# Counting gathered tiles in order, and two node stages with two sets of buffers, in a graph network kernel

## What was changed

SyncE waits for the tiles of each pass in order and bumps one semaphore per pass, `s_arr[k]`, once for each. A new table row holds, for every fourth step, the number of the tile that the fourth of these steps reads, plus one; TensorE loads eight of these per round of 32 steps and waits for `s_arr[k]` to reach it, once in four steps. GpSimd's wait before reuse of a semaphore goes to `s_arr[k]` and comes beside its wait for a free slot. In the third layer's pass ScalarE, which scales the rows, bumps `s_arr` itself. The loads of edge attributes and of the table `q_flat` move from SyncE's queue to ScalarE's. `N0` and `N3` get two of `HG`, `aT`, `HS` and of each PSUM bank, each wait points two groups back, and the stages of VectorE and ScalarE lie more groups apart.

```diff
-ROW_B, ROW_SLOT = 0, 32
+ROW_B, ROW_SLOT, ROW_TILE = 0, 32, 64
+QUAD = 4
...
+
+        aT2 = [aT, gate[:, 6 * BANK:7 * BANK]]
+        HG2 = [HG, gate[:, 3 * BANK:4 * BANK].rearrange("p (j d) -> p j d", j=GN)]
+        HS2 = [HS, gate[:, 4 * BANK:5 * BANK].rearrange("p (j d) -> p j d", j=GN)]
...
+        s_hs = [sem("s_hs0"), sem("s_hs1")]
...
-        s_gs = sem("s_gs")
+        s_arr = [sem(f"s_arr{k}") for k in range(3 + LAYERS)]
...
-            "hst": (1, 1, 1, 1, 1, 1, 1),
+            "hst": (1, 0, 1, 1, 1, 1, 0),
...
-            z_dram = a["edge_attr_64_n2"].rearrange("(p c) d -> p c d", p=EW_P)
-            e_dram = a["edge_attr_64"].rearrange("(p c) d -> p c d", p=EW_P)
-
-            def ew_load(c, q):
-                at = bass.ds(c * EW_C, EW_C)
-                sp.dma_start(za[:, q, 0, :, :], z_dram[:, at, :]).then_inc(s_ewl[q], 16)
-                sp.dma_start(za[:, q, 1, :, :], e_dram[:, at, :]).then_inc(s_ewl[q], 16)
-
-            for q in range(2):
-                ew_load(q, q)
-            with sp.Fori(0, EW_CHUNKS // 2 - 1) as i:
-                for q in range(2):
-                    sp.wait_ge(s_ewc, 2 * i + q + 1)
-                    ew_load(2 * i + 2 + q, q)
-            sp.wait_ge(s_ewc, EW_CHUNKS)
-            sp.dma_start(ew_flat[0:E].rearrange("(p c) -> p c", p=EW_P), ew_t).then_inc(s_ews, 16)
+            def arrivals(k, tiles):
+
+                def one(r, u):
+                    sp.wait_ge(s_g[u], 16 * (k * uses(u) + r + 1))
+                    sp.sem_inc(s_arr[k], 1)
+
+                with sp.Fori(0, FEED) as r:
+                    for u in range(RD):
+                        one(r, u)
+                for u in range(tiles - FEED * RD):
+                    one(FEED, u)
 
...
-            h_store(N0, lambda i: HS[:], s_a6, b("a6", N0))
...
-            sp.wait_ge(s_qrdy, 1)
-            sp.dma_start(q_flat.rearrange("(b p h) -> p b h", p=TB, h=BLK), Q).then_inc(s_qst, 16)
-            sp.wait_ge(s_qst, 16)
-            q_of = q_flat.rearrange("(j c) -> j c", c=PB * BLK)
-
-            def q_load(j, q):
-                sp.dma_start(Qb[:, q, :], q_of[bass.ds(j, 1), :].broadcast_to((P, PB * BLK))) \
-                    .then_inc(s_qld[q], 16)
-
-            for j in range(PLACES):
-                if j >= 2:
-                    sp.wait_ge(s_pl, j - 1)
-                q_load(j, j % 2)
+            arrivals(PASS_L0, ET)
+
+            for i in range(NG):
+                sp.wait_ge(s_a6, b("a6", N0) + i + 1)
+                sp.dma_start(rows_of[:, i * GN:(i + 1) * GN, :], HS2[i % 2][:, :, :]).then_inc(s_hs[i % 2], 16)
 
             for l in range(LAYERS - 1):
+                arrivals(PASS_L1 + l, ET)
                 h_store(G0 + l, lambda i: HS[:], s_a6, b("a6", G0 + l))
+            arrivals(PASS_L1 + LAYERS - 1, ET)
...
             h_store(N2, lambda i: group(HN, i), s_hg, b("ln", N2))
+            arrivals(PASS_L3, T3)
...
                 for t in range(t0, t1):
+                    if t % 4 == 0 and t >= RD:
+                        pool.wait_ge(s_arr[k], t + 4 - RD)
                     if t % 4 == 0 and t + 3 >= RING:
                         pool.wait_ge(s_mm, k * S + t + 3 - RING + BLK)
-                    elif t % 4 == 0 and t >= RD:
-                        pool.wait_ge(s_mm, k * S + t + 4 - RD)
                     gather(G[:, t % RING, 0:D], table, ix[:, t:t + 1]).then_inc(s_g[t % RD], 16)
...
             def one_round(k, r, n, extra=None, steps=RD):
-                slots = b_i if k != PASS_L3 else b3_i
-                tiles = ET if k != PASS_L3 else T3
+                lists = b_i if k != PASS_L3 else b3_i
                 _, at_g = nc.values_load_multi_w_load_instructions(
-                    slots[ROW_SLOT:ROW_SLOT + 1, bass.ds(r * RD, steps)], engines=[mybir.EngineType.PE],
+                    lists[ROW_SLOT:ROW_SLOT + 1, bass.ds(r * RD, steps)], engines=[mybir.EngineType.PE],
                     min_val=0, max_val=RING - 1,
                     skip_runtime_bounds_check_because="a slot is a tile's number modulo RING")
+                _, upto = nc.values_load_multi_w_load_instructions(
+                    lists[ROW_TILE:ROW_TILE + 1, bass.ds(r * (RD // QUAD), steps // QUAD)],
+                    engines=[mybir.EngineType.PE], min_val=1, max_val=T3)
                 for u in range(steps):
                     s = r * RD + u
-
-                    if not (isinstance(s, int) and s >= tiles):
-                        if k == PASS_L2:
-                            pe.wait_ge(s_gs, s + 1)
-                        else:
-                            pe.wait_ge(s_g[u], 16 * (k * uses(u) + r + 1))
+                    if u % QUAD == 0:
+
+                        pe.wait_ge(s_arr[k], upto[u // QUAD])
                     pe.wait_ge(s_add, k * S + s + 1)
                     pe.wait_ge(s_m, k * S + s + 1)
...
 
             def n0_in(i):
                 pe.wait_ge(s_hg, b("ln", N0) + i + 1)
-                pe.wait_ge(s_a2, b("a2", N0) + i)
-                turn(4, lambda j: HG[:, j, :], s_a1)
+                if i >= 2:
+                    pe.wait_ge(s_a2, b("a2", N0) + i - 1)
+                turn(4 + 2 * (i % 2), lambda j: HG2[i % 2][:, j, :], s_a1)
 
             def n0_mm(i):
                 pe.wait_ge(s_a2, b("a2", N0) + i + 1)
-                pe.wait_ge(s_a10, b("a10", N0) + i)
-                mm(bank(0), w_node[:], aT).then_inc(s_a3, 1)
+                if i >= 2:
+                    pe.wait_ge(s_a10, b("a10", N0) + i - 1)
+                mm(bank(i % 2), w_node[:], aT2[i % 2]).then_inc(s_a3, 1)
 
             def n0_back(i):
                 pe.wait_ge(s_a4, b("a4", N0) + i + 1)
-                pe.wait_ge(s_a6, b("a6", N0) + i)
-                turn(5, new_h, s_a5)
+                if i >= 2:
+                    pe.wait_ge(s_a6, b("a6", N0) + i - 1)
+                turn(5 + 2 * (i % 2), new_h, s_a5)
 
             unrolled([(0, n0_in), (1, n0_mm), (2, n0_back)])
...
@@ -937,14 +940,16 @@
 
             def n3_in(i):
                 pe.wait_ge(s_a8, b("a8", N3) + i + 1)
-                pe.wait_ge(s_a2, b("a2", N3) + i)
-                turn(4, lambda j: HG[:, j, :], s_a1)
+                if i >= 2:
+                    pe.wait_ge(s_a2, b("a2", N3) + i - 1)
+                turn(4 + 2 * (i % 2), lambda j: HG2[i % 2][:, j, :], s_a1)
 
             def n3_mm(i):
                 pe.wait_ge(s_a2, b("a2", N3) + i + 1)
-                pe.wait_ge(s_a6, b("a6", N3) + i)
+                if i >= 2:
+                    pe.wait_ge(s_a6, b("a6", N3) + i - 1)
                 for j in range(GN):
-                    last = mm(ps[:, 0, j * D:(j + 1) * D], aT[:, j * P:(j + 1) * P], w3T[:])
+                    last = mm(ps[:, i % 2, j * D:(j + 1) * D], aT2[i % 2][:, j * P:(j + 1) * P], w3T[:])
                 last.then_inc(s_a3, 1)
 
             unrolled([(0, n3_in), (1, n3_mm)])
...
+                at = slice(ROW_TILE, ROW_TILE + 32)
+                link(V.scalar_tensor_tensor(tau[at, 0:steps], to_bb[at, :], -1.0, srow[at, 0:steps],
+                                            ALU.mult, ALU.add))
+                link(V.tensor_scalar(to_b[at, 0:steps // QUAD], tau[at, QUAD - 1:steps:QUAD], 1.0, None, ALU.add))
...
+            def n0_rows(i):
+                dve.wait_ge(s_a5, b("a5", N0) + i + 1)
+                if i >= 2:
+                    dve.wait_ge(s_hs[i % 2], 16 * (i // 2))
+                V.tensor_copy(flat(HS2[i % 2]), bank(5 + 2 * (i % 2))).then_inc(s_a6, 1)
...
-            unrolled([(0, lambda i: norm_step(N0, i)), (2, rows_copy(N0))])
+            unrolled([(0, lambda i: norm_step(N0, i)), (4, n0_rows)])
...
             def n3_y(i):
-                dve.wait_ge(s_a1, b("a1", N3) + i)
+                if i >= 2:
+                    dve.wait_ge(s_a1, b("a1", N3) + i - 1)
                 for j in range(GN):
                     at = bass.ds(i * GN + j, 1)
-                    ins = V.scalar_tensor_tensor(HG[:, j, :], acc3[:, at, 0:D].rearrange("p t d -> p (t d)"),
+                    ins = V.scalar_tensor_tensor(HG2[i % 2][:, j, :], acc3[:, at, 0:D].rearrange("p t d -> p (t d)"),
                                                  inv_s[:, at], HN[:, at, :].rearrange("p t d -> p (t d)"),
                                                  ALU.mult, ALU.add)
                 ins.then_inc(s_a8, 1)
...
             def n3_out(i):
                 first.turn(i, 1)
                 dve.wait_ge(s_a3, b("a3", N3) + i + 1)
-                dve.wait_ge(s_hst, 16 * (stores(N3) + i))
+                dve.wait_ge(s_hs[i % 2], 16 * (N0_STORES[i % 2] + i // 2))
+                to = HS2[i % 2]
                 for j in range(GN):
-                    ins = V.tensor_tensor(HS[:, j, :], ps[:, 0, j * D:(j + 1) * D], b3[:], ALU.add)
+                    ins = V.tensor_tensor(to[:, j, :], ps[:, i % 2, j * D:(j + 1) * D], b3[:], ALU.add)
                 first(ins)
-                V.tensor_tensor(flat(HS), flat(HS), xg(i), ALU.add).then_inc(s_a6, 1)
-
```

(78 more changed lines are left out.)

## What the kernel has to compute

```python
def _L0_gnn_ref(feat, src, dst, edge_weight, eps):
    neigh = segment_sum(feat[src] * edge_weight[:, None], dst)
    return (1.0 + eps) * feat + neigh

def _L1_gnn_ref(x, edge_index, edge_attr, z, W_node, b_node, conv_weight, ...):
    h = relu(x @ W_node + b_node)
    edge_weight = sum(z * edge_attr, axis=1)
    for i in range(3):
        m = h @ conv_weight[i]
        agg = segment_sum(edge_weight[:, None] * m[src], dst)
        h = _gru_cell(agg, h, ...)
    return h

def _L2_gnn_ref(...):          # alphas: from edge attributes; srcs_dense: 16 products of a node row
    srcs = alphas[rels] * srcs_dense[rels, src]
    return relu(zeros.at[dst].add(srcs).at[dst].add((vfts @ update)[dst]))

def _L3_gnn_ref(x, edge_index, W, b):       # row, col = edge_index
    agg = segment_sum(x[col], row) / maximum(deg, 1.0)[:, None]
    return (x + agg) @ W.T + b

for layer in (L0, L1, L2, L3):
    h = relu(layernorm(x))
    x = x + layer(h, ...)
```

## The kernel as it stood

| | |
|---|---|
| time, median of 3 runs | 7019.04 us (7014.34 to 7019.46) |
| time of the profiled execution | 7035.17 us |
| its span | 7033.4 us |
| PE busy | 4620.0 us (66%) |
| DVE busy | 3857.3 us (55%) |
| ACT busy | 891.5 us (13%) |
| POOL busy | 4861.6 us (69%) |
| L577 POOL, 3928 + 784 indirect loads | 3796.4 + 750.9 us busy |
| chain that ended last | POOL 41%, issue 18%, PE 17%, DMA 16%, DVE 6% |

### Its profile

How to read it: one execution, slowest core, us unless ns; L and a number is a source line. 1 busy time by engine, 2 the same in 40 slices (tenths; PEclk the granted TensorE clock), 3 DMA queues, 4 the chain that set the end, 5 groups by cost and what they waited for, 6 DMA issues and landing times.

```text
span 7033.4 us, 79990 instructions
## 1 busy us (share of the span) xinstructions
PE 4620.0 (66%) x13602; PEld 3088.8 (44%) x13603; DVE 3857.3 (55%) x12642; ACT 891.5 (13%) x2184; POOL 4861.6 (69%) x5075
## 2 busy tenths in 40 slices
PE   4555554666666877777877776697655665666665
PEld 3333333443434555555555554433333334333334
DVE  6666664666666655555666664444444445333334
ACT  1000002000000211111311110043323332000000
POOL 6777771777775477777677777565777774777773
PEclk5555555555555655555855555697555555555555
DMA  4333331222222111111111111144111111111111
GB/s 134 100 101 101 100 103 39 70 72 73 72 72 52 50 52 52 53 52 51 36 51 53 52 52 53 32 185 152 52 48 52 52 52 46 53 53 52 53 53 40
DMA packets 261964, 469.33 MB, mean 67 GB/s; under 512 B 91761, under 2 KB 166994, under 8 KB 255459
## 3 DMA queue, kind: packets, MB, share of 16 engines
q0 software_dynamic: 158800, 311.43, 16.4%
q1 hardware_dynamic: 96395, 152.51, 6.4%
q10 hardware_dynamic: 6536, 2.81, 0.2%
HBM read 389.97 MB, written 78.45 MB: 67 GB/s over the span
## 4 chain that ended last, share of the span: by engine, by line
POOL 41%; issue 18%; PE 17%; DMA 16%; DVE 6%; DVEq 1%; ACT 1%; ACTq 0%; POOLq 0%; SPq 0%
POOL G L577 41%; PE ps L671 15%; DMA G<-h_rows,ix_src 15%; PE ps L731 1%; DVE M L1091 1%; DVE HNA L1111 1%; DVE X L1111 1%; DVEq L1100 0%; DMA t_rows<-G 0%; DVEq L1111 0%; DVE gate L1136 0%; DVE sorting L1263 0%; DVE pos_f L1264 0%; DVE sorting L1261 0%; DVE bst L1041 0%
## 5 line engine op out<-in xcount | busy, mean ns | idle before, releaser
L671 PE MATMUL ps<-G,M 128*128 x10000 | 3676.1, 483 | 2143.7 <-DMA G<-h_rows,ix_src 1182.1
L577 POOL DMA_INDIRECT G<-h_rows,ix_src x3928 | 3796.4, 966 | 1357.0 <-issue 1023.6
L671 PEld LDWEIGHTS ps<-G,M 128*128 128x128 f32 x10000 | 2438.5, 308 | 3384.0 <-issue 3372.4
L1111 DVE TENSOR_TENSOR HNA<-HNA,ps 128x128 f32 (+1 forms) x3328 | 956.4, 287 | 1485.2 <-PE ps L671 1470.4
L1091 DVE TENSOR_SCALAR M<-irow,rel,w_l 128x128 f32<-128x128 f32 x3328 | 1192.1, 360 | 213.9 <-issue 208.0
L577 POOL DMA_INDIRECT G<-t_rows,pos x784 | 750.9, 958 | 275.8 <-issue 237.8
L1111 DVE TENSOR_TENSOR HTA<-HTA,ps 128x129 f32 x840 | 243.6, 290 | 545.4 <-PE ps L671 543.4
L671 PE MATMUL ps<-sorting 128*128 128x128 f32 x1568 | 491.7, 417 | 3.2 <-issue 2.1
L1608 ACT ACTIVATE sorting<-sorting,pk 128x128 f32<-128x128 f32 x784 | 250.6, 390 | 1532.4 <-DVE sorting L1272 1529.6
L671 PEld LDWEIGHTS ps<-sorting 128*128 128x128 f32 x1568 | 422.7, 329 | 4.1 <-issue 3.8
L1111 DVE TENSOR_TENSOR X<-X,ps 128x128 f32 x832 | 239.0, 287 | 306.3 <-PE ps L671 302.9
(11 more groups left out here) (247 smaller groups left out, 2164.7 us busy)
## 6 DMA issues: line engine op xcount, KB each, us to landing
G<-h_rows,ix_src POOLq DMA_INDIRECT x3928, 2.5
t_rows<-G SPq DMA_DIRECT2D x49, 1024.0 KB, 4.0
HTA<-in_edge_attr_n SPq DMA_DIRECT2D x50, 500.0 KB
HTA<-in_edge_attr SPq DMA_DIRECT2D x50, 500.0 KB
sorting<-q_flat SPq DMA_DIRECT2D x98, 196.0 KB, 3.2
G<-t_rows,pos POOLq DMA_INDIRECT x784, 2.5
h_rows<-HS SPq DMA_DIRECT2D x39, 256.0 KB
h_rows<-HNA SPq DMA_DIRECT2D x26, 256.0 KB
```

Source lines behind the costliest of these rows:

```text
L577: return nc.gpsimd.indirect_dma_start(to, None, table, bass.IndirectOffsetOnAxis(ap=ix, axis=0))
L671: return nc.tensor.matmul(dst, lhsT, rhs, start=start, stop=stop, skip_group_check=True)
L1111: V.tensor_tensor(to, to, ps[:, u % SLOTS, 0:n], ALU.add).then_inc(s_add, 1)
```

## Expected

GpSimd's indirect loads were taken to set the pace of each gather pass. Pass ends 160, N0 50, N3 22 and a stall 10, less 15 for half clock, made 227 us saved: 6795 us, range 6745 to 6865.

## Timing with the edit

The kernel now needs 3.6% less time.

The kernel took 6767.91 us (median of 8 runs, 6761.79 to 6772.68) where the kernel before took 7019.25 us beside it: ratio 0.964, 95% interval 0.9629 to 0.965, 251 us less. The profiled execution took 6776.63 us.

The account below looks back on a forecast made before the run.

Parts of the forecast that it names:

- The sum, 227 us forecast: Whole kernel: 160 + 50 + 22 + 10 - 15 = 227 us saved, for a forecast of 6795 us.
- the main term: Ends of the six gather passes: steps waiting only for the tile they read run inside the pass, saving 160 us.
- GpSimd sets the pace of a pass: Gather passes: GpSimd's indirect loads take 1.24 us a tile, and counting arrivals leaves that pace as it is.
- The ends of the passes: After each pass's last arrival: some 48 steps become four or so, about 3 us; 160 us saved over six passes.
- The term of 25 us: Ends of the five passes after the first: about 25 us saved in each.
- N0, 50 us forecast: N0, 13 groups in about 125 us: two buffers bring a group from 9.6 to about 5 us, saving 50 us.
- N3, 22 us forecast: N3, 73 us at about 5.6 us a group: 22 us counted as saved.
- A stall inside the third layer's pass: Middle of the third layer's pass: the stall there may give 10 us more.
- Gate stages at half clock: Gate groups: without the dense tail before them, first groups may run at half clock, losing about 15 us in all.
- The strongest way to be slower: SyncE's per-tile work or GpSimd's added wait: 0.1 us on 4712 loads costs 470 us, about 7260 us; slower 0.03.

## Afterwards

### Why the prediction was right, term by term

**The main cause.** A gather step used to wait for the tile with its own number, though it reads a tile up to 48 numbers lower; the change makes it wait for the tile that it reads. The steps that used to follow the last arrival of each pass now run inside the pass, where GpSimd sets the pace and TensorE and VectorE have time to spare. The ends of the six passes, from the last load to the last add, went from 217.0 to 41.5 us. With the whole change kept but the waited-for number set back to the step's own, the ends took 242.5 us and the kernel 6986.56 us, so neither the counting nor the fewer waits brings the time. The second cause is the distance between the stages in N0 and N3 together with the second set of buffers, 104 us (70.9 + 33.2); the buffers without the distance gave 8 us, the distance without the buffers was not run. Each part alone: 133 us with the arrivals, 107 us with the node stages.

**The sum, 227 us forecast: 251 us by medians, 259 in the profiled executions.** The mechanism of the main term was right. That the sum came so close is in part luck: the gains were sized 50 us too low and the feared loss in the gate stages 13 us too high, and 31 us of losses elsewhere were not forecast.

**GpSimd sets the pace of a pass, before and after: right.** The prediction took 1.24 us a tile and no change there. The gap between two loads is 0.305 us in the median of both traces, behind a wait or not, so the further wait on GpSimd for each four loads adds nothing to the gaps; the loads themselves became longer, as told below. Waits of GpSimd for the kernel after (us in total, times, longest):

```profile
...
POOL G L574 <- issue: 1194.4, 3918, 0.3
POOL G L574 <- SPq L493: 179.9, 590, 0.3
...
POOL G L574 <- PE ps L672: 60.1, 197, 0.3
...
```

No wait for the count or for TensorE is longer than the 0.3 us that stand between any two loads.

**The ends of the passes, 160 us forecast: 175.5 us.** About 3 us were to be left behind the last arrival; in the last pass TensorE starts its last four steps at 6730.60 us and the last add ends at 6733.70. The first pass gave 38.5 us (36 forecast), the first two gated passes 34.4 and 30.5, the other three 24.7, 24.4 and 23.0 (25 forecast for each of the five). The term of 25 us was sized on the last pass, which has nothing but steps; that the work of the first two gated passes besides their steps made their ends longer was not taken apart.

**N0, 50 us forecast: 70.9. N3, 22 us forecast: 33.2.** The step that was mis-sized is the length of a group, about 5 us in the prediction; 50.46 us over 13 groups are 3.9. The prediction does not say how it came to 5: its row gives about 4.3 us of TensorE and 3.5 of ScalarE to a group of 9.6, with TensorE at a granted clock of 0.63. Its own figures, 13 groups from 9.6 to 5 us, make 60 us and not 50. In N0 the clock rose from 0.60 to 0.87 as TensorE's wait for a normalised group fell from 5.56 us (at 1169.02 us before) to 1.14 us (at 1115.78 us after), and its 144 matmuls fell from 48.73 to 30.24 us. What is left is ScalarE, one group after another without a pause (timeline of the kernel after):

```profile
...
1114.07 1.66 ACT L1575 ACTIVATE gate<-X,nbias,rstd 128x128 f32<-128x128 f32 x4
1115.60 0.59 ACT L1617 COPY gate<-ps 128x512 f32<-128x512 f32 x1
1116.07 0.71 ACT L1636 ACTIVATE gate<-ps,b_node 128x512 f32<-128x512 f32 x1
1116.65 0.70 ACT L1637 ACTIVATE HTA<-ps,b_node 128x512 f32<-128x512 f32 x1
1117.22 1.67 ACT L1575 ACTIVATE HG<-X,nbias,rstd 128x128 f32<-128x128 f32 x4
...
```

That is 3.15 us a group. In N3 it is VectorE that is busy most, 34.10 of 40.87 us. The prediction put the gain down to the buffers; buffers without the distance gave 3.6 us in N0 and 4.2 us in N3. In N0 that is since VectorE's copy for an old group stands in order ahead of the statistics that a new group starts with.

**A stall inside the third layer's pass, 10 us forecast: 12.5 us.** TensorE and VectorE stop there to build the last layer's lists. GpSimd used to stall 9.73 and 3.38 us; now both are gone, and with the waited-for number set back alone they return (17 us). Steps that run ahead by the block number free their slots earlier.

**Gate stages at half clock, 15 us of loss forecast: 2.3 us.** The half clock came, but for a short time. In the first gate stage the granted clock is 0.50 in the first 5 us and 0.98 in the next 5, where it was 0.70 and 1.00 behind the dense end of the pass. In the second gate stage TensorE is busy all of a 40 us stretch at a granted clock of 1.00 (2.4 GHz) as before, and the three gate stages took 501.6 us where they took 499.3.

**What was not forecast, 31 us given back.** The first gather starts 8.5 us later, the second 5.5 us (66.30 us before, 71.76 us after): ScalarE's queue now issues the first edge loads at 57.61 us, ahead of the landing of the last row stores, for which GpSimd waits. Issued behind those stores, they let the first gather start at 62.54 us, but the second load was only 4.4 us earlier and no shorter time can be told from the runs. The Trainium skill, "DMA: Bandwidth & Descriptors", section "Queues, rings and completion order", has each DMA engine take packets in turn from the queues that have work; the later landing of the stores agrees with that. The six passes took 8.6 us more, although the stall above was saved: their loads took 21 us more, as more of them are stretched (told below). N2 took 1.5 us more. Between the two parts run alone on one chip the loads of the passes differ by 38 us.

**The strongest way to be slower did not come.** SyncE's wait and increment for each tile were feared at 0.1 us a load. From the start of the last load to the first matmul behind its arrival it took 4.86 us in the last pass (6725.74 to 6730.60), and 4.73 us before (6928.33 to 6933.06); the gaps on GpSimd stayed at 0.305 us. The row that the prediction set against this fear, TensorE's 18 matmuls in 3.68 us, says nothing of SyncE or GpSimd. A smaller cost did come: with the waited-for number set back, so that counting has no use, the kernel took 6986.56 us, and 6899.78 us with the node stages alone and no counting.

### What to carry to other kernels

When consumers lag producers by a known amount, wait for the item that is read and not for the one with the step's own number: inside a stage bound by the producer little of it shows, but the whole lag is paid again at every end of the stage (23 to 39 us for each of six passes here). Two sets of buffers bring little (8 us of 104 here) while an engine's program order puts the old group's last operation ahead of the new group's first one; set the distance between stages as well, and read from the timeline whether one engine then runs without a pause. Size such a stage with the fast engine times that follow, not with those of an engine that was kept waiting: here TensorE's 48.73 us became 30.24.

### What the runs showed of the hardware

Gather loads are stretched by long operations of VectorE, and the order of starts decides. In the first pass of the kernel after, a load without an operation of 0.6 us or longer beside it takes 0.947 us on average; 67 of the 784 took over 1.1 us, and each of the 67 had over 0.3 us of such an operation beside it. An example from the fourth pass; the first operation begins inside a load, and the second load begins inside an operation:

```profile
...
3653.84 0.94 POOL L574 DMA_INDIRECT G<-h_rows,ix_src  x1 [0.30 <-PE ps L672]
...
3654.18 0.68 DVE L1287 TENSOR_TENSOR sorting<-irow,gate 128x512 f32<-128x512 f32 x1
...
3654.78 0.69 DVE L1287 TENSOR_TENSOR sorting<-irow,hs_t 128x512 f32<-128x512 f32 x1
...
3655.09 1.20 POOL L574 DMA_INDIRECT G<-h_rows,ix_src  x1 [0.30 <-issue]
...
```

The second load ends 0.82 us after the operation in which it began. So it is throughout the third and fourth pass: 170 loads begin while a long operation has over 0.2 us left to run, 124 of the 125 loads over 1.1 us are among them, and in the median the 170 end 0.82 us after that operation. Another 140 loads, in which a long operation begins at least 0.3 us before their end, take 0.947 us on average, and none of them is over 1.1.

With the long edge product and sum of the first pass made short, 33 such loads were left and the pass's loads took 995.1 us in place of 1016.5. In the last pass, where VectorE has little besides its steps, none is over 1.1 us.

The Trainium skill, "SBUF — State Buffer", section "SBUF: two separate sides", has a port pair that VectorE, in a two-port mode, or with two SBUF inputs against a GpSimd operation that reads SBUF, and GpSimd lock for a whole instruction, whichever starts first, and says of the two-port mode that it starves DMAs issued by GpSimd. The trace agrees as to the order: in these two passes a load waits for the end of an operation that runs when it begins, and one that begins later does not lengthen it. Whether these operations take that lock no run here shows.

The counted arrivals made more loads of this kind: over 1.1 us took, on one chip, 73, 79 and 52 in the first, third and fourth pass with the arrivals alone, 42, 36 and 23 with the node stages alone, and those three passes took 3035.8 us in place of 2991.7, first to last load. The long operations overlap the loads for as long in both (162.5 and 160.4 us in the first pass), but with the arrivals 171 loads of the third and fourth pass begin while one has over 0.2 us left, and 92 with the node stages. With the waited-for number set back there are 160, so it comes with the counting, or with the loads that moved to ScalarE's queue, and not with the tile that is waited for. That the burst of four steps shifts the starts against each other is only argued.

TensorE's granted clock also rose inside the passes, where steps now come in fours: from 0.50 (1.2 GHz) in nearly every stretch of a gated pass to between 0.53 and 0.77 in the 40 us stretches of the second of them, and of the third up to 4120 us. In the last 200 us of the third, where TensorE has only its steps, it is 0.50 as before. It bought nothing there, as GpSimd sets the pace.
